# Three phases of a transformer block as one program, with matmuls of neighbouring phases interleaved at the two joints

### What is the reference?

```python
def ffn(x):                         # INTER = 1376, weights ternary
    xf = x / 128.0
    inter = silu(xf @ w_gate.T) * (xf @ w_up.T)
    inter_q = trunc(clip(inter * 128, -128, 127)).astype(int8)
    down = inter_q.astype(float32) @ w_down.T
    return trunc(clip(down * 128, -128, 127)).astype(int8)

x = x + 0.5 * ffn(layernorm(x))
x = x + attn(layernorm(x))          # 32 heads of 16, rotary positions, causal softmax,
                                    # plus a gated softmax over 10 adapter keys, then w_proj
x = x + 0.5 * ffn(layernorm(x))
```

### Which lines change?

The three blocks become one. FeedForward is now a class whose pieces (gate, up, down, silu and so on) can be put anywhere in the step list. Tensors of the phases that share space are laid over each other by hand, and gate and up weights are stored tile by tile, in memory and on chip, so one contiguous load brings a tile of both. At the first joint the list opening() puts the last four down tiles of f1 among the first query and key products of attention and then runs the first two groups' maxima among the adapter's and value products; weights of attention are cut during the last tiles of f1. At the second joint early_tiles() loads and cuts six of f2's weight tiles during slots 3 to 5 of batch 3 and puts three gate tiles and two up tiles of f2 into slots 6 and 7, and closing() puts the rest of f2's batch 0 among the output products of batch 3.

```diff
+        (self.w_gu,), (self.w_qkv, self.stacks, self.parts), (_, self.raw_late) = space(
+            "weights", 4 * NK * INTER,
+            [("gate_up", [P, 4 * NK * INTER], F32R)],
+            [("qkv", w_qkv, F32R), ("stacks", [KROWS + 3, SLOTS, GH, 2, T], BF16), ("parts", [P, 2, 3, T], BF16)],
+            [("below", w_qkv, F32R), ("raw_qkv", [P, 2, 3 * C], F32)])
...
-def ffn_phase(nc, sh, tag, base, x_src, x_dst, wgT, wuT, wdT, ident_dram, wqkvT=None):
...
+class FeedForward:
...
+    def tile(self, part, j):
+        m = rows(j)
+        return self.sh.w_gu[:, (2 * j * P + part * m) * 2 * NK:(2 * j * P + (part + 1) * m) * 2 * NK]
+    def columns(self, part, which, j, k):
+        m = rows(j)
+        return self.tile(part, j)[:, (which * NK + k) * m:(which * NK + k + 1) * m]
+    def raw_gate_up(self, j):
+        if self.second and j < EARLY_TILES:
+            raw = self.sh.raw_odd[:, :] if j % 2 else self.sh.staging[:, 4 * C:6 * C]
+        else:
+            raw = self.sh.staging[:, j % 2 * 2 * C:(j % 2 + 1) * 2 * C]
+        return raw[:, 0:2 * NK * rows(j)]
+    def up_bank(self, b, j):
+        early = self.second and isinstance(b, int) and b == 0 and j < EARLY_UPS
+        return (5 if early else UP) + j % 2
+    def load_gate_up(self, sp, j):
+        wait(sp, self.s_gate_lo, j - 1)
+        wait(sp, self.s_up_lo, j - 1)
+        m = rows(j)
+        block = self.w_gate_up[j * P * 2 * C:(j * P + m) * 2 * C].rearrange("(p m) -> p m", p=P)
+        sp.dma_start(self.raw_gate_up(j), block).then_inc(self.s_raw_gu[j % 2], 16)
...
+def bank_of(b, *step):
+    if b == 0 and step[0] == "qk" and step[1] < 2:
+        return SPARE + step[2]
+    return LONG_BANK.get(step)
+def opening():
+    return [
+        ("ones",), *[("fx", k) for k in range(NK)], ("fdown", 0), *pieces("qk", 0, 0), ("fout", 0), ("fstore", 0), ("fres", 2),
+        *turn(0, 0), *pieces("qk", 0, 1), *turn(0, 1), ("fdown", 1), ("hi", 0), ("rest", 0), ("fout", 1), ("mid", 0), ("low", 0),
+        ("stack", 0), ("fstore", 1), ("fres", 3), ("stack", 1), *pieces("qk", 1, 0), *pieces("qk", 1, 1), ("fdown", 2),
+        *turn(1, 0), *turn(1, 1), ("fout", 2), ("fstore", 2), ("constants",), ("fdown", 3), ("masks",), ("fout", 3), ("fstore", 3),
+        *pieces("qk", 2, 0), *maxima(0, 0, 1, 2), ("cut_aw",), ("ak",), *maxima(0, 3), ("av",), *maxima(0, 4, 5), ("ascore", 0),
+        ("asub", 0), *maxima(0, 6), ("hi", 1), ("rest", 1), ("v", 0, 0), ("v", 0, 1), *maxima(0, 7), ("mid", 1), ("low", 1),
+        ("stack", 2), ("aexp", 0), ("v", 0, 2), ("v", 0, 3), *maxima(0, 8), ("vcopy", 0), *maxima(0, 9, 10), ("neg", 0), *turn(2, 0),
+        ("anorm", 0), *pieces("qk", 2, 1), *maxima(1, 0), ("mrow", 0), ("toprow", 0), *turn(2, 1), *maxima(1, 1, 2), ("amix", 0),
+        *maxima(1, 3), ("ascore", 1), ("asub", 1), *maxima(1, 4, 5), ("aout", 0), ("v", 1, 0), ("v", 1, 1), *maxima(1, 6, 7, 8),
+    ]
+def closing():
+    inner = []
+    for j in range(EARLY_TILES, NJ):
+        inner += [("fgate", j), ("fsilu", j), ("fup", j), ("fmul", j), ("fsign", j), ("fahead", j - EARLY_TILES),
+                  ("fdload", 2 * (j - EARLY_TILES) + 1), ("fdcut", 2 * (j - EARLY_TILES)), ("fdload", 2 * (j - EARLY_TILES) + 2),
+                  ("fdcut", 2 * (j - EARLY_TILES) + 1), ("ftrunc", j), ("fcast", j)]
+    return [
+        ("fup", 2), ("pv", 7, 2), ("pv", 7, 3), ("fmul", 2), ("fgate", 3), ("fsilu", 3), ("fsign", 2), ("oT", 7), ("onorm", 7),
+        ("ftrunc", 2), ("fup", 3), ("fcast", 2), ("resload", 0), ("resload", 1), ("yt", 3), ("fload", 6), ("fload", 7), ("ylo", 3),
+        ("fmul", 3), ("fgate", 4), ("fsilu", 4), ("fsign", 3), ("ftrunc", 3), ("fcast", 3), *pieces("proj", 0), ("out", 0),
+        ("fcut", 6), ("fload", 8), ("fup", 4), ("fmul", 4), *pieces("proj", 1), ("out", 1), ("fsign", 4), ("ftrunc", 4), ("fcast", 4),
+        ("fgate", 5), ("fsilu", 5), ("fcut", 7), ("fload", 9), ("fup", 5), ("fmul", 5), ("resload", 2), *pieces("proj", 2), ("out", 2),
+        ("fsign", 5), ("fcut", 8), ("fload", 10), ("resload", 3), ("ftrunc", 5), ("fcast", 5), *pieces("proj", 3), ("fdload", 0), ("out", 3),
+        ("fcut", 9), ("fcut", 10), *inner, ("fdcut", 10),
+    ]
+def early_tiles():
+    plan = []
+    for j in range(EARLY_TILES):
+        plan.append((3 + j // 2, 6 + j % 2 * 3, 8, "fcut", j))
+        plan.append((3, 2 * j, 10, "fload", j) if j < 2 else (3 + j // 2, 4 if j % 2 else 3, 10, "fload", j))
+    for slot, unit, *steps in (
+            (6, 5, ("fgate", 0)), (6, 7, ("fsilu", 0)), (6, 9, ("fup", 0)), (6, 10, ("fmul", 0)),
+            (7, 1, ("fgate", 1)), (7, 2, ("fsign", 0)), (7, 3, ("ftrunc", 0), ("fsilu", 1)), (7, 4, ("fup", 1)), (7, 6, ("fmul", 1)),
+            (7, 7, ("fgate", 2)), (7, 8, ("fcast", 0), ("fsign", 1)), (7, 9, ("ftrunc", 1), ("fsilu", 2)), (7, 10, ("fcast", 1))):
+        for step in steps:
+            plan.append((slot, unit, 8, *step))
+    return [((NB - 1) * G * NU + slot * NU + unit, rank, (NB - 1, *step)) for slot, unit, rank, *step in plan]
 def schedule():
-    plan = []
+    plan, moved = early_tiles(), set()
     for b in range(NB + 1):
         for at, rank, step in batch_schedule():
-            if (b > 0 or step[0] not in BEFORE_FIRST) and (b < NB or step[0] in BEFORE_FIRST):
+            if b == NB and step[0] not in BEFORE_FIRST or b == 0 and step[0] in BEFORE_FIRST:
+                continue
+            if b == 0 and at < 0 or b == NB - 1 and at >= G * NU:
+                moved.add((b, *step))
+            else:
                 plan.append((b * G * NU + at, rank, (b, *step)))
-    plan += [(-5 * NU + 9, 9, (0, "ak")), (-5 * NU + 10, 9, (0, "av"))]
-    plan.append((NB * G * NU + 8 * NU, 9, (NB - 1, "stage")))
-    return [step for _, _, step in sorted(plan, key=lambda x: x[:2])]
+    middle = [step for _, _, step in sorted(plan, key=lambda x: x[:2])]
+    ends = [[(b, *step) for step in part()] for b, part in ((0, opening), (NB - 1, closing))]
+    own = {step for part in ends for step in part if step[1][0] != "f" and step[1] not in ("ones", "constants", "masks", "cut_aw", "ak", "av")}
+    assert own == moved, own ^ moved
+    return ends[0] + middle + ends[1]
-def attention_phase(nc, sh, base, x_src, x_dst, wpT, wte, gating, consts, ffn_weights):
...
+def run_phases(nc, ctx, sh, f1, f2, h1, h2, wqkvT, wpT, wte, gating, ident_dram, consts):
...
+        f1.inner_pe(pe, 0)
+        f1.outer_pe(pe, 0, True, True)
+        with pe.Fori(1, NB - 1) as b:
+            pe.wait_ge(f1.s_lo, f1.lo_done(b, NK - 1))
+            f1.inner_pe(pe, b)
+            f1.outer_pe(pe, b, False, True)
+        pe.wait_ge(f1.s_lo, f1.lo_done(NB - 1, NK - 1))
+        f1.inner_pe(pe, NB - 1)
+        for step in steps:
+            b, kind, *a = step
+            if kind == "fx":
+                f1.transpose_x(pe, NB, a[0])
+            if kind == "fdown":
+                f1.down(pe, NB - 1, a[0], False)
+            if kind == "fgate":
+                j, = a
+                if j == 0:
+                    pe.wait_ge(s_max, NB * G * NU)
+                    pe.wait_ge(*short_read(NB, "xt", NK - 1))
+                f2.gate(pe, 0, j)
+            if kind == "fup":
+                j, = a
+                if j < 2:
+                    free, used = early_up_bank(j)
+                    pe.wait_ge(free, used)
+                if j == EARLY_UPS:
...
+        def cut_qkv(j):
+            k = j - 7
+            if k == 0:
+                act.wait_ge(f1.s_up, (NB - 1) * NJ + 6)
+            if k >= 0:
+                act.wait_ge(sh.s_w[k], 16)
+                act.activation(w[:, HI, k, :], sh.raw_qkv(k), ACT.Copy).then_inc(sh.s_w_hi, 1)
...
+        sp.wait_ge(f1.s_up, (NB - 1) * NJ + 8)
+        for k in range(2, NK):
+            sp.dma_start(sh.raw_qkv(k), wqkvT[k * P:(k + 1) * P, :]).then_inc(sh.s_w[k], 16)
...
-        ffn_phase(nc, sh, "f1", 0, x, h1, *ffn_weights, ident, wqkvT=w_qkvT)
-        attention_phase(nc, sh, NB, h1, h2, w_projT, wte, gating, consts, ffn_weights)
-        ffn_phase(nc, sh, "f2", 2 * NB, h2, out, *ffn_weights, ident)
+        f1 = FeedForward(nc, ctx, sh, "f1", 0, x, h1, w_gate_up, w_downT)
+        f2 = FeedForward(nc, ctx, sh, "f2", 2 * NB, h2, out, w_gate_up, w_downT)
+        run_phases(nc, ctx, sh, f1, f2, h1, h2, w_qkvT, w_projT, wte, gating, ident, consts)
...
+    gate_up = np.stack([w_gate.T, w_up.T]).reshape(2, NK, P, INTER).transpose(2, 0, 1, 3)
+    tiles = np.concatenate([gate_up[..., j * P:j * P + rows(j)].reshape(-1) for j in range(NJ)])
```

More of the change, by code:

```diff
@@ L131, in sem @@
             return ctx.enter_context(nc.semaphore(f"all_{name}"))
[L133 to L145, removed]
@@ L146, in __init__, with space @@
-        sb("weights_space", [P, 4 * NK * INTER])
+        def space(name, words, *layouts):
+            tensors = []
+            for layout in layouts:
+                with ExitStack() as here:
```

(208 more changed lines are left out.)

1531 lines of the change are left out of this document (759 added, 772 removed).

### What did one profiled run look like?

One profiled execution on the slowest core, in us unless ns is written; L12 is line 12 of the kernel. 1 busy time (PEld: TensorE's weight loads), 2 busy tenths in 40 slices (PEclk: granted clock), 3 DMA queues, 4 the chain that ended last, 5 costly groups with the idle time before them and its releaser, 6 DMA issues. The chain is left out here.

```text
span 1366.8 us, 20363 instructions
## 1 busy us (share of the span) xinstructions
PE 1242.2 (91%) x7292; PEld 891.7 (65%) x7292; DVE 833.0 (61%) x1480; ACT 554.5 (41%) x958; POOL 323.2 (24%) x448
## 2 busy tenths in 40 slices
PE   5999999999758898989998998897959999999998
PEld 4878788887645555556555565554437788887886
DVE  4765556555756676676666776685515856555544
ACT  3533333333312454555454544544625433233232
POOL 3610000000632234333332333333317400000000
PEclk9999999999878999999999999999989999999999
DMA  5502020121324333343324333533035220010101
GB/s 178 148 25 70 1 93 0 31 108 47 99 33 62 62 52 50 46 86 65 72 35 86 63 76 51 91 51 77 31 96 170 78 93 1 31 62 0 62 0 47
DMA packets 75160, 86.39 MB, mean 63 GB/s; under 512 B 9008, under 2 KB 50560, under 8 KB 75072
## 3 DMA queue, kind: packets, MB, share of 16 engines
q1 hardware_dynamic: 74784, 84.71, 26.5%
q10 hardware_dynamic: 288, 0.52, 0.1%
HBM read 47.07 MB, written 12.58 MB: 44 GB/s over the span
## 5 line engine op out<-in xcount | busy, mean ns | idle before, releaser
L1213 DVE TENSOR_REDUCE at_top<-at_ps 128x1 f32<-128x384 f32 (+3 forms) x352 | 218.4, 637 | 137.1 <-PE at_ps L928 135.2
L325 PE MATMUL f_ps<-all_xT,all_w_gu 128*128 128x512 f32 (+1 forms) x704 | 279.4, 397 | 14.0 <-POOL all_w_gu L442 12.6
L327 PE MATMUL f_ps<-all_xT,all_w_gu 128*128 128x512 f32 (+1 forms) x704 | 278.3, 395 | 0.0
L326 PE MATMUL f_ps<-all_xT,all_w_gu 128*128 128x512 f32 (+1 forms) x704 | 277.6, 394 | 0.0
L1053 ACT ACTIVATE at_probs<-at_ps 128x512 f32<-128x512 f32 (+1 forms) x352 | 188.4, 556 | 208.1 <-PE at_ps L949 206.8
L343 PE MATMUL f_ps<-f_w_dn,f_inter 128*128 128x512 f32 (+1 forms) x704 | 168.1, 394 | 0.0
L926 PE MATMUL at_ps<-at_stacks 96*128 96x384 bf16 (+3 forms) x512 | 139.9, 306 | 27.0 <-DVE at_top L1213 20.8
L325 PEld LDWEIGHTS f_ps<-all_xT,all_w_gu 128*128 128x128 f32 (+1 forms) x704 | 131.3, 187 | 46.8 <-POOL all_w_gu L442 13.0
L481 DVE SCALAR_TENSOR_TENSOR f_prod<-f_sign,f_prod 128x512 f32<-128x512 bf16 (+1 forms) x120 | 98.4, 820 | 92.2 <-ACT f_sign L383 64.5
L326 PEld LDWEIGHTS f_ps<-all_xT,all_w_gu 128*128 128x128 f32 (+1 forms) x704 | 131.7, 187 | 32.9
L327 PEld LDWEIGHTS f_ps<-all_xT,all_w_gu 128*128 128x128 f32 (+1 forms) x704 | 131.2, 186 | 33.3
(11 more groups left out here) (132 smaller groups left out, 1713.1 us busy)
## 6 DMA issues: line engine op xcount, KB each, us to landing
at_stacks<-all_parts SPq DMA_DIRECT2D x384, 64.0 KB
h<-all_res SPq DMA_DIRECT2D x32, 256.0 KB, 2.1
all_xa<-h SPq DMA_DIRECT2D x8, 1024.0 KB, 6.8
all_res<-h SPq DMA_DIRECT2D x32, 256.0 KB, 2.8
all_staging<-in_w_gateT SPq DMA_DIRECT2D x20, 256.0 KB, 3.0
all_staging<-in_w_upT SPq DMA_DIRECT2D x20, 256.0 KB, 3.5
all_staging<-in_w_downT SPq DMA_DIRECT2D x20, 256.0 KB, 3.5
all_res<-in_x SPq DMA_DIRECT2D x16, 256.0 KB, 3.3
```

What stands on the lines that cost most here:

```text
L325: pe.matmul(out, w_gu[:, HI, which, k, cols], xT[:, HI, k, :], start=(k == 0), stop=False)
L326: pe.matmul(out, w_gu[:, HI, which, k, cols], xT[:, LO, k, :], start=False, stop=False)
L327: mm = pe.matmul(out, w_gu[:, LO, which, k, cols], xT[:, HI, k, :], start=False, stop=(k == NK - 1))
L1213: dve.tensor_reduce(top[:, g % 2, t, h0:h0 + nh], ps[:, bank, 0:nh * m].rearrange("p (h k) -> p h k", h=nh), AX, ALU.max).then_inc(s_max, 1)
```

### What were the times without the change?

| | before |
|---|---|
| time, median of 3 runs | 1380.15 us (1370.45 to 1381.18) |
| profiled execution, its own time | 1368.53 us |
| span of that execution in the trace | 1366.8 us |
| granted TensorE clock, mean | 0.974 of full |
| TensorE matmul busy | 1242.2 us, 91% of the span |
| VectorE busy | 833.0 us, 61% |
| ScalarE busy | 554.5 us, 41% |
| GpSimd busy | 323.2 us, 24% |

### Did it help?

The kernel now needs 0.54% less time.

The changed kernel takes 1371.51 us (median of 15 runs, 1363.4 to 1377.78) against 1378.44 us before (15 runs, 1370.45 to 1383.47). The ratio is 0.9946 with a 95% interval of 0.9924 to 0.9967: about 7 us gained, where 38 were forecast (1342 us).

A forecast was written before the change was run, and what follows sets the result against it. The prediction took TensorE to bound the kernel, with gains only at the joints: 24 + 16 - 3 + 1 = 38 us, so 1380 - 38 = 1342 us, with 1322 to 1362 us as the range.

The forecast's parts named there:

- TensorE bounds the feed-forward batches and the joints have idle time to give: Whole kernel: TensorE is busy for 91% of the span, so gains come only at joints, where it idles or clocks lower.
- I take about 24 us of the 34.6: First joint, 380 to 460 us: 24.5 us idle plus about 10 us of low clock; about 24 us won.
- I take 16 us: Second joint: 19 us of idle time and low clock, the largest piece a 12.6 us weight wait; 16 us won.
- 3 us given back: Second joint, last slots: early weight cuts, silu and sign pieces ahead of exponentials cost 3 us, by estimate.
- Contiguous weight loads shorten that by 1 us at most: Kernel start: the first transpose's 14.9 us wait for normalised x shortens by 1 us at most, counted as 1.
- The way to the other side: Joints: badly placed feed-forward pieces hold up exponentials and maxima; new waits eat both gains, and time ends near 1385 us.

### Why was the prediction wrong?

The main cause: the interleaving at the two joints gave nothing in sum, because it filled the old holes and opened new ones at other places in the step lists, 44 us of waits in the profile (18.1, 11.8, 9.1 and 5.2 us). Three edits of order alone, which take no work away (f2's next input normalised between the tiles, a memset on GpSimd started later, a load issued earlier), brought the kernel from 1371.5 to 1349.4 us. What the change did gain is put down to its weight layout, which made f1 2.7 us and f2's last batches 2.2 us shorter in the changed kernel: put into the kernel before by itself, it gave a ratio of 0.9898, a larger gain than the whole change with 0.9946. By these two ratios the interleaving as it stands costs about 0.5%, though their intervals overlap (0.9865 to 0.9931, 0.9924 to 0.9967). With the three edits it is worth about 1% beyond the layout (0.9803, interval to 0.9851). That is about 13 us, where 37 were forecast for the joints. What holds back the rest is open; waits of 7.0 and 6.5 us and a stretch at a clock of 0.57 are among what is left.

- That TensorE bounds the feed-forward batches and the joints have idle time to give: right.
- "I take about 24 us of the 34.6" at the first joint: this step failed. The prediction took VectorE's total of work, 47.2 us in its window of 80, as what would limit the shortened joint. VectorE's total was not the limit: it is busy for 57 of the 109 us there. What ended the waits was order: a memset on GpSimd over VectorE's last truncation (with the memset moved, the wait fell from 11.8 to 5.5 us), a load behind twelve others in SyncE's list (moved ahead of them, the kernel took 7.8 us less by the medians), and a residual still in flight (5.2 us, for which nothing was tried). The term was between -6 and 0, not +24: to the first scores the joint took 108.9 us in place of 102.4 to 102.8, and to the first scores of batch 1 as long as before (245.9 us, against 243.7 to 246.7). The window, from 380 us on, also left out the joint's longest hole, the 9.3 us between two programs at 356 to 366; the change did remove it, and the new waits took that gain too.
- "I take 16 us" at the second joint, with 3 us given back: the 12.6 us wait for f2's first weights did go, and TensorE is busy for 35.5 of 40 us where it had been for 23.4. But the step looked no further than the joint's old hole. The same list that brought f2's tiles forward put the normalisation of f2's next batch behind all of them, and TensorE waited 18.1 us for it, 50 us later. Around this joint, from batch 3's first scores to f2's batch 2, the changed kernel took 304.0 us, where kernels without interleaving took 297.8 to 303.2: nothing in place of the 13 us forecast. With the normalisation back between the tiles the kernel took 1358.74 us, 12.8 less.
- "Contiguous weight loads shorten that by 1 us at most": mis-sized. The first transpose indeed waited as long as before, but the layout was priced as a matter of loading only. With it the matmuls of 128-column tiles start every 0.2266 us in place of 0.2317, about 9.6 us over 1920 of them, and by itself it took 14.5 us off (9.5 to 18.6 by the interval). Of that, the records show 4 us in f1 and 3.5 us in f2's last batches; the rest isn't located.
- The way to the other side that the prediction gave, new waits that eat both gains, is what happened at the joints; its 1385 us missed what the layout brought. It had named the exponentials and maxima as what would be held up; it was a truncation, a load and a normalisation.
- That TensorE can't hold its full clock through fuller joints is not the cause: with the three edits the mean granted clock rose from 0.965 to 0.975 while the time fell. The low clock stood behind the waits, where they were.

### What carries over to other kernels?

When pieces are moved into a common list, write down for each moved consumer who feeds it and where that feeder now stands in its own engine's list, and look as far as the next batch: here a filled hole of 12.6 us came back there as one of 18.1. A step that costs its own engine nothing, like a small memset or a load without haste, is placed by what it holds up on others. Try a layout by itself before it is counted as part of a schedule.

### What did the runs show of the hardware?

A GpSimd memset of only three partitions took 6.92 us for 8192 elements each and held a VectorE tensor_scalar from SBUF to SBUF until it was over, 6.74 us in place of 0.43; VectorE's subtractions that read PSUM ran at 0.65 us each under the same memset. VectorE's scalar_tensor_tensor with two inputs in SBUF, 0.69 us elsewhere, took 1.7 to 2.6 us beside GpSimd's weight subtractions of 3.4 to 3.8 us. The same matmuls of 128 x 128 weights and 512 columns start 2% closer together when the weight block lies in a tile-by-tile layout; why was not tried. The 96-column tile (0.2318 us between starts) and the down tiles (0.2285 us) did not get quicker, and the weight loads themselves took 188 ns in both layouts. The adapter's matmuls of 10 columns, behind the waits of the first joint, ran at half clock (0.50 granted from 400 to 410 us), 0.35 us each, where before most took 0.25 us.
